# ScalarE's own DMA queue for the mean squares and inverse roots of differential attention

### Which function is being tuned?

```python
q, k = rope(h @ Wq) * scaling, rope(h @ Wk)              # 32 half heads of 32
probs = softmax(q k^T)                                   # per half head
w = probs[:, :, 0] - lam * probs[:, :, 1]                # 16 heads
attn = w @ v                                             # 64 wide per head
rms = rsqrt(mean(attn * attn, axis=-1) + EPS)
attn = attn * rms * subln_g * (1.0 - LAMBDA_INIT)
x = x + ga * (attn @ Wo)
h = layernorm(x) * (1 + cb) + sb
x = x + gb * bitlinear(silu(bitlinear(h, w_gate)) * bitlinear(h, w_up), w_down)
```

### What does the change do?

The four transfers of a duo's means and roots move from SyncE's function `hop` to a new one that ScalarE calls after the two exps of a step. Some of their steps and of VectorE's move too: for the MS step `ms`, the load of the means from `ms + 2` to `ms + 3`, the inverse roots from `ms + 4` to `ms + 5`, their store from `ms + 4` to `ms + 6`, the broadcast from `ms + 5` to `ms + 8`, `attend` from `ms + 8` to `ms + 10`. MS itself comes 14 steps after the duo's end for the first eight duos (the first query tile), 12 as before for the others. O comes 26 steps after a tile's end for the first tile and 24 for the others, 22 before. The broadcast still waits until the duo before has been attended.

```diff
+wide = lambda dd: dd < 8
...
         if kind == "MS":
-            return duo_end(f) + 12
+            return duo_end(f) + (14 if wide(f) else 12)
...
         if kind == "O":
+            first = 128 * (f + 1) + (26 if wide(8 * f + 7) else 24)
             if key[2] or not f:
-                return 128 * (f + 1) + 22 + key[2]
+                return first + key[2]
 
             rounded = after(("SC", f - 1), 13)
-            return rounded and max(128 * (f + 1) + 22, rounded)
+            return rounded and max(first, rounded)
...
-                elif s == ms + 1:
-                    y.wait_ge(sm("ms_set"), dd + 1)
-                    y.dma_start(bass.AP(dr["mscr"], 4096 * i, [[512, 2], [1, 512]]),
-                                bass.AP(msS, 0, [[64 * QT, 2], [1, QT]])).then_inc(sm("ms_stored"), 16)
-                elif s == ms + 2:
...
+        def hop(s):
+
+            for dd in range(max(0, s // 16 - 4), min(32, s // 16)):
+                i, ms = dd % 2, done[("MS", dd)]
+                if s == ms + 1:
+                    s_.wait_ge(sm("ms_set"), dd + 1)
+                    s_.dma_start(bass.AP(dr["mscr"], 4096 * i, [[512, 2], [1, 512]]),
+                                 bass.AP(msS, 0, [[64 * QT, 2], [1, QT]])).then_inc(sm("ms_stored"), 16)
+                elif s == ms + 3:
+                    s_.wait_ge(sm("ms_stored"), 16 * (dd + 1))
+                    s_.dma_start(mt[:], bass.AP(dr["mscr"], 4096 * i, [[8, 128], [1, 8]])).then_inc(sm("mt_in"), 16)
+                elif s == ms + 6:
+                    s_.wait_ge(sm("y_set"), dd + 1)
+                    s_.dma_start(bass.AP(dr["yscr"], 4096 * i, [[8, 128], [1, 8]]), yt[:]).then_inc(sm("y_stored"), 16)
+                elif s == ms + 8:
+                    s_.wait_ge(sm("y_stored"), 16 * (dd + 1))
+                    if dd:
+                        s_.wait_ge(sm("attn_set"), dd)
+                    for pl in range(2):
+                        s_.dma_start(rb[64 * pl:64 * (pl + 1), :],
+                                     bass.AP(dr["yscr"], 4096 * i + 512 * pl, [[0, 64], [1, 512]])).then_inc(sm("rb_in"), 16)
+
         for s in range(end_step + 1):
             if s < NSTEP:
                 exps(s)
+            hop(s)
...
                 elif s == ms:
                     mean_square(dd)
-                elif s == ms + 4:
+                elif s == ms + 5:
                     rms(dd)
-                elif s == ms + 8:
+                elif s == ms + 10:
                     attend(dd)
```

More of the change, by code:

```diff
@@ L482, in hop @@
             for dd in range(max(0, s // 16 - 4), min(32, s // 16)):
-                i, e, ms = dd % 2, duo_end(dd), done[("MS", dd)]
+                i, e = dd % 2, duo_end(dd)
                 if s == e + 2:
@@ L499, in hop @@
                                     bass.AP(dr["rscr"], 4096 * i + 1024 * r, [[0, 64], [1, 1024]])).then_inc(sm("ratio_in"), 16)
-                elif s == ms + 1:
-                    y.wait_ge(sm("ms_set"), dd + 1)
-                    y.dma_start(bass.AP(dr["mscr"], 4096 * i, [[512, 2], [1, 512]]),
-                                bass.AP(msS, 0, [[64 * QT, 2], [1, QT]])).then_inc(sm("ms_stored"), 16)
-                elif s == ms + 2:
-                    y.wait_ge(sm("ms_stored"), 16 * (dd + 1))
-                    y.dma_start(mt[:], bass.AP(dr["mscr"], 4096 * i, [[8, 128], [1, 8]])).then_inc(sm("mt_in"), 16)
-                elif s == ms + 4:
[L508 to L516, removed]
         def tile_moves(f, s):
```

### What does the profiler show before the change?

How to read it: one execution, slowest core, us unless ns; L and a number is a source line. 1 busy time by engine, 2 the same in 40 slices (tenths; PEclk the granted TensorE clock), 3 DMA queues, 4 the chain that set the end, 5 groups by cost and what they waited for, 6 DMA issues and landing times.

```text
span 2452.4 us, 36819 instructions; the slowest of 8 cores (2426.2 to 2452.4 us)
## 1 busy us (share of the span) xinstructions
PE 1911.1 (78%) x10793; PEld 647.4 (26%) x10952; DVE 1454.9 (59%) x2533; ACT 1375.5 (56%) x1519; POOL 574.8 (23%) x546
## 2 busy tenths in 40 slices
PE   2557896975568776889899789988988999496968
PEld 1123331211111121333223223332332333142423
DVE  3343786455536566666653766656365666668882
ACT  2233566876667655777777578776766777000100
POOL 3132562333333321112211112212111131300000
PEclk8778995556655576999989899998999999697979
DMA  9849886566677852333235323232542322251203
GB/s 195 168 71 225 269 275 208 183 203 211 193 224 226 217 158 58 88 103 89 56 104 154 92 71 106 89 71 70 150 115 69 98 86 63 48 184 39 77 1 112
DMA packets 174751, 319.95 MB, mean 130 GB/s; under 512 B 52380, under 2 KB 89500, under 8 KB 166112
## 3 DMA queue, kind: packets, MB, share of 16 engines
q0 software_dynamic: 55344, 190.86, 27.8%
q1 hardware_dynamic: 119216, 126.73, 19.1%
HBM read 301.77 MB, written 43.01 MB: 141 GB/s over the span
## 4 chain that ended last, share of the span: by engine, by line
PE 39%; DMA 19%; DVE 17%; issue 12%; ACT 5%; POOL 4%; SPq 2%; DVEq 1%; ACTq 0%; POOLq 0%
PE pm L860 7%; PE pv L860 6%; PE pv L837 5%; PE pb L824 4%; PE pz L840 3%; DMA wfp<-wd 3%; PE pm L874 3%; PE pv L874 2%; DMA zt<-zscr 2%; ACT eB L1027 2%; DMA wmb<-wmod 2%; PE pv L749 2%; DMA zscr<-zs 2%; DMA qd<-qo 1%; POOL ua L641 1%
## 5 line engine op out<-in xcount | busy, mean ns | idle before, releaser
L1025 ACT ACTIVATE eA<-pb,mneg 128x1024 bf16<-128x1024 f32 x512 | 572.3, 1118 | 453.6 <-PE pb L824 452.8
L1027 ACT ACTIVATE eB<-pb,mneg 128x1024 bf16<-128x1024 f32 x512 | 569.3, 1112 | 0.0
L837 PE MATMUL pv<-eA,vv 128*64 128x512 bf16 x1024 | 383.5, 463 | 105.6 <-POOL sqn L648 90.4
L824 PE MATMUL pb<-qq,kk 32*128 32x512 bf16 x2048 | 320.2, 441 | 97.4 <-ACT eB L1027 77.5
L838 PE MATMUL pv<-eB,vv 128*64 128x512 bf16 x1024 | 384.1, 463 | 0.0
L860 PE MATMUL pv<-xqt,wob 128*128 128x512 bf16 x985 | 246.8, 384 | 33.1 <-DVE xqt L1370 24.6
L860 PE MATMUL pm<-xqt,wob 128*128 128x512 bf16 x985 | 242.3, 379 | 16.4 <-DVE prod L1394 6.7
L840 PE MATMUL pz<-eA,c_o 128*32 128x512 bf16 x1024 | 234.1, 451 | 0.0
L840 PE MATMUL pz<-eB,c_o 128*32 128x512 bf16 x1024 | 233.9, 450 | 0.0
L641 POOL TENSOR_TENSOR ua<-Ww,rAB 64x512 f32<-64x512 f32 x64 | 111.1, 1736 | 520.5 <-DMA rAB<-rscr 518.0
L1046 ACT ACTIVATE th<-gs 128x512 f32<-128x512 f32 x128 | 80.9, 632 | 258.2 <-DVE gs L1383 258.0
(11 more groups left out here) (213 smaller groups left out, 2701.6 us busy)
## 6 DMA issues: line engine op xcount, KB each, us to landing
wfp<-wd POOLq DMA_DIRECT2D x32, 1024.0 KB, 7.7
xt<-wg POOLq DMA_DIRECT2D x16, 1024.0 KB, 11.3
xt<-wu POOLq DMA_DIRECT2D x16, 1024.0 KB, 7.2
kk<-kd SPq DMA_DIRECT2D x128, 128.0 KB, 3.1
wfp<-wg POOLq DMA_DIRECT2D x16, 1024.0 KB, 7.1
vv<-vd SPq DMA_DIRECT2D x64, 256.0 KB, 3.7
rAB<-rscr SPq DMA_DIRECT2D x64, 256.0 KB, 4.2
wfp<-wu POOLq DMA_DIRECT2D x16, 1024.0 KB, 8.4
```

The source lines that it names most:

```text
L824: ins = t.matmul(b[:, 512 * h:512 * (h + 1)], k[r:r + 32, ks], q[r:r + 32, :], start=True, stop=True, tile_position=(r, 0))
L837: t.matmul(pv0[0:64, :], va, a[:, hs], start=first, stop=last, tile_position=(0, 0))
L1025: s_.activation(eA[s % 2][:], pb0[:], AF.Exp, scale=float(SCAL), bias=mneg[:, 2 * p:2 * p + 1]).then_inc(sm("exp_a"), 1)
L1027: s_.activation(eB[s % 2][:], pb1[:], AF.Exp, scale=float(SCAL), bias=mneg[:, 2 * p + 1:2 * p + 2]).then_inc(sm("exp_b"), 1)
```

### How fast was the old version?

| | before |
|---|---|
| median of 3 runs | 2452.08 us |
| the profiled execution's own time / its span | 2453.54 us / 2452.4 us |
| TensorE matmul busy | 1911.1 us (78%) |
| VectorE busy | 1454.9 us (59%) |
| ScalarE busy | 1375.5 us (56%) |
| exps (two lines, 512 each) | 572.3 and 569.3 us, 1118 and 1112 ns each |
| TensorE's values matmul idle until GpSimd's `sqn` | 90.4 us |
| GpSimd's idle time until `rAB` has landed | 518.0 us |
| SyncE waits for the means `msS` / the roots `yt` | 367.6 us / 343.0 us, 32 times each |

### What was predicted before the run?

It took a loop of latencies to bound the first query tile and TensorE the last three. From 2452 us, minus 50 gained and plus 20 lost, it forecast 2422 us, range 2382 to 2470.

### What happened to the run time?

New time over old: 1.0154, so slower.

The changed kernel is slower: the ratio to the kernel before is 1.0154, 95% interval 1.0125 to 1.0182. The profile is of the execution that took 2487.77 us.

A forecast was written before the change was run, and what follows sets the result against it.

The forecast's parts named there:

- 50 us of gain in the first query tile: First query tile: of TensorE's 90.4 us waiting for normalized squares at the mean-square matmul, 50 us would go.
- 20 to 25 us of ScalarE's waits and issues: Last three tiles: about 1 us lost in each of 24 duos, 20 to 25 us with the DMA issues.
- strongest case against itself: ScalarE's waits hold every duo by 2.5 us (80 us), weight stream frees only 45 us: 2487 us; slower overall had 0.27.
- wait about 2 us per duo at this store: Later duos: VectorE's root chain moves one step later, so ScalarE waits about 2 us at the root store.
- TensorE has slack against the exps: Last three tiles: TensorE is the bound with under 1 us of slack, so about 1 us per duo is lost.
- the issue of five DMAs per duo on ScalarE: ScalarE's queue, each duo: 0.33 us for a root store and 1.11 us for the two broadcasts, counted as cost.
- start it 5 us sooner and give it two steps more: First tile: sums' store some 5 us sooner, matmul two steps later another 4.5 us, up to 9 us off each stall.
- the store of the means would find its data: ScalarE's queue: the mean-square stores should find their data ready; no cost was counted.
- counting the stall as latency of the hops: First tile: the kernel is bound by a loop of latencies, TensorE's 90.4 us in 7 waits, the chain beginning with the sums' store.
- the weight stream as sharing the loop: First tile: VectorE's weight stream shares the loop and short stalls give less, so 50 us of the 90 counted.
- The tail: End of the kernel: output projection two steps later swaps places with the previous tile's work, so about level.

### Why was the prediction wrong?

It forecast 2422 us in a range of 2382 to 2470, as 50 us of gain in the first query tile less 20 to 25 us of ScalarE's waits and issues in the later ones. The kernel became 1.5% slower instead. As a mean of the cores, the steps of the first tile gained 1.5 us and not 50, those of the later tiles (160 to 511) lost 35.8 us and not 20, and the rest of the execution gained 4 us. The larger miss is the gain that did not come; what made the kernel slower is the wait in the later tiles. The prediction's own strongest case against itself, 2487 us, meets the measured time by luck: it set 80 us of waits against 45 us of gain.

**The main cause of the slowdown.** In each of the last 24 duos ScalarE's queue holds the store of the inverse roots in front of the next exps, at a place that it reaches before VectorE has finished the roots. With this one store moved a single step later, and nothing else, the kernel took 1.0011 times the time of before (0.9993 to 1.0028) instead of 1.0154, and steps 160 to 511 1158.9 us instead of 1199.0.

**The wait was sized rightly, its price was not.** The prediction expected ScalarE to wait about 2 us per duo at this store; it waited 49.2 us in steps 160 to 511 as a mean of the cores, 2.2 us for each of the 22 duos whose store falls there. The step that failed is the next one, that TensorE has slack against the exps and loses only about 1 us: moving the store took 40.1 us away, 1.8 us per duo. In steps 192 to 511, 20 duos, it took 33.0 us, 1.65 per duo, out of the steps that stand behind the wait, and 14.7 us out of the steps two later. So part of the price comes after the wait. These are stretches of one duo of the changed kernel (core 0: start and end us, length; busy us of TensorE, its weight loads, VectorE, ScalarE and GpSimd with their instructions; granted clock; DMA share and GB/s):

```profile
1570.00:1575.00 5.00, 4.54 (x34) 1.53 (x32) 3.50 (x10) 3.96 (x5) 0.00 (x0) 1.00 0.43 111
1575.00:1580.00 5.00, 2.86 (x20) 0.94 (x16) 3.32 (x11) 2.35 (x3) 0.00 (x0) 1.00 0.03 1
1580.00:1582.00 2.00, 1.82 (x10) 0.88 (x11) 0.83 (x2) 1.57 (x3) 0.00 (x0) 0.88 0.03 8
1582.00:1583.30 1.30, 1.30 (x4) 0.21 (x2) 0.56 (x1) 0.83 (x1) 0.00 (x0) 0.50 0.27 101
1583.30:1585.20 1.90, 1.90 (x14) 0.40 (x13) 0.00 (x0) 0.00 (x0) 0.00 (x0) 0.57 0.25 69
```

TensorE was busy 2.86 of 5 us around the wait, and behind it its granted clock was 0.50, the 1.2 GHz level, and a values matmul took 0.63 us where it had taken 0.40 at 1.00. This delays the fifth step behind the duo's end. Over steps 192 to 511 of all cores, TensorE's granted clock averaged 0.82 in the fourth steps and 0.91 in the fifth; with the store a step later it averaged 0.98 and 0.97. The Trainium skill, "TensorE: Matmul & The Clock Gate", section "HAM oscillation — how this bites in real kernels", describes a kernel whose matmuls run at the lower clock after each wait for a DMA. The trace agrees that a wait is followed by the lower clock, but here the wait was for an exp, and the clock fell only when the engine was busy again (0.88 on average in the 2 us to 1582).

**The issues were overrated.** The prediction added the issue of five DMAs per duo on ScalarE to the cost. With the two broadcasts, the longest of them, back on SyncE the kernel took 1.0168 times the time of before, no less than with them on ScalarE (1.0154). They are issued while an exp runs. With all five issues on ScalarE, and only the store a step later, steps 160 to 511 took 1158.9 us; with all five on SyncE they took 1160.5.

**The gain of 50 us in the first tile did not come.** The reading was: TensorE stands for the squares because a chain of hops behind the duo's end is too long; start it 5 us sooner and give it two steps more. The first half came true: the sums' store came 8.3 us behind its copy in the kernel before and 0.1 us in the changed one. TensorE's waits for the squares fell as well, from 78.7 to 16.4 us. Yet steps 1 to 159 took 505.1 us before and 503.6 after. Two steps of the prediction failed.

The first is that the store of the means would find its data. It did not: in the first tile ScalarE stood at that store for 46.5 us, in about six waits per core, nearly all of them at the end of a duo, and TensorE waited 63.2 us for the first exps of steps, where it had waited 0.9 (means of the cores). The stall had moved from TensorE to ScalarE. One of these waits (core 6 of the changed kernel; start us, us, instruction, idle time before it and what ended that):

```profile
617.73 0.61 PE L872 MATMUL pm<-sqn,c_blk 128*128 128x512 bf16 x1
...
624.78 2.29 DVE L1129 TENSOR_REDUCE wsp<-wfp 128x1 f32<-128x2048 f32 x1 [5.73 <-DMA wfp<-wd]
...
626.98 0.68 DVE L1244 COPY msS<-pm 128x512 f32<-128x512 f32 x1
...
628.40 1.11 ACT L1010 ACTIVATE eA<-pb,mneg 128x1024 bf16<-128x1024 f32 x1 [5.67 <-DVE msS L1244]
```

The matmul of the means was done at 618.34, but VectorE copied its result only at 626.98, because a weight piece stood before it in VectorE's list and waited for its load. It was so in all 47 of these waits (8 cores): the copy came directly behind a weight piece, on average 11 us after TensorE had begun the matmul, and in 31 of them VectorE had waited for a load of weights shortly before.

The second is counting the stall as latency of the hops. The two later matmuls alone moved the stall from the thirteenth to the fifteenth step of a duo, undiminished (75 us less at one, 80 more at the other), and made these steps 14 us longer. With half the bytes in the weight loads the same steps fell by 40.5 us, though the hops landed sooner too in that kernel. The prediction named the weight stream as sharing the loop, and then gave it too little.

TensorE's clock is a part that the prediction left out. In steps 1 to 159 its matmuls were busy for 366.9 us at a granted clock of 0.63 before (means of the cores), and for 393.4 us at 0.56 in the changed kernel, with some 30 matmuls fewer. Its idle time fell by 27.9 us and its busy time rose by 26.5. With the two later matmuls alone it was busy for 387.9 us, also at 0.56. Whether the lower clock took the gain, or only filled time in which TensorE would have stood, no run separates.

ScalarE's queue did win 20 us in the first tile (with the same step numbers, these steps took 524.1 us with the transfers on SyncE and 503.6 on ScalarE), and the later steps cost 19. The chain of waits of the changed kernel shows a ring through ScalarE (core 6, start us, us, link):

```profile
617.65 7.03 DMA wfp<-wd
...
626.98 0.69 DVE msS L1244
627.75 0.50 ACTq L1020
...
645.21 11.35 DMA rb<-yscr
656.73 0.76 DVE attnq L1280
657.69 1.26 POOL ua L626
...
664.56 0.51 POOL sqn L633
...
665.53 6.88 DMA wfp<-wd
...
674.71 0.69 DVE msS L1244
```

A weight load lets VectorE reach the means; ScalarE, standing at their store, goes on with the steps until it may issue the broadcast; `attend` follows, GpSimd's next normalization waits for it, and the next weight load stands behind that in GpSimd's list. One turn is 47.7 us (626.98 to 674.71), about what 16 steps took there. That this ring keeps the first tile where it was is argued from the chain; no run cut it, and none moved the store of the means alone.

**The tail was right.** From step 511 to the end it took 370.2 us before and 367.8 after.

### What carries over to other kernels?

A DMA store in the queue of a compute engine that sets the pace cost here not its issue but its wait: place it where the producer has long been done, and look for that place in the trace of the producer, in steps of the consumer. A wait of some 2 us on the engine that feeds TensorE can be paid for twice, at once and again when the granted clock falls behind it. A stall at the end of a chain is not the length of the chain: if it stays undiminished when the waiting instruction comes later, or turns up on another engine, look for the loop or the list that sets the pace, and ask of each store moved whether its data will be there.

### What did the runs show of the hardware that was not expected?

ScalarE issued two broadcast DMAs, 1.60 us of its queue, while its exps ran on without a gap (1580.72 to 1582.83 us in the duo shown); the same queue, waiting for a semaphore ahead of a DMA, kept the exp behind it for 3.42 us. And the granted clock fell to 0.50 after TensorE's idle time of 2.31 us had ended at 1580.17, when the engine was busy again (1.82 of the 2 us to 1582, at 0.88 on average): the price of a wait can stand in the step after next.
